# A four-layer graph network on one core: edge features kept in step order while the edge list is ranked, and row scatters moved between stages

## What was changed

- The edge features, the source node and the type of an edge lie together in one input (`edge_all`, rows of 66 numbers, 264 bytes). The 128 gathers of `rank_edges` fetch four such rows (1056 bytes) on each partition where they fetched 32 bytes. They land in a ring of four buffers; GpSimd copies the ends out of each buffer, and the SP queue writes each buffer (four steps) to `feat_d`.
- `edge_mlp` loads the features of a step from `feat_d` through the SP queue, for 14 of its 15 turns; the last turn still gathers them. ScalarE copies them into a dense buffer ahead of TensorE's transposes.
- `edge_mlp` issues 11 groups of row scatters, one per turn, in its first 11 turns. The first `attend` issues none (12 before), `update_nodes` 57 (55 before), `project_out` 24 (25 before).
- In `rank_edges` the x rows are gathered after the lanes, where they came before; the records are filled after 12 of the 26 lookups instead of 6; the row loads go through ScalarE's queue.
- In the first `make_tables` 8 row scatters come ahead of the first table row where 23 did; two follow each table row where one did, until the 48 are issued.

```
-MAKE_GROUPS, UPDATE_GROUPS, ROW_TURNS = 12, 55, 12
+MAKE_GROUPS, ROW_TURNS, UPDATE_GROUPS = 12, 11, 57
...
+EROW = ED + 2
+WIDE_N, WIDE_K = 4, 4
+KEPT_TURNS = 14
+KEPT = KEPT_TURNS * P
...
-    MAKE_AT = 6
+    MAKE_AT = 12
...
+        wide = S["X"].rearrange("p b f -> p (b f)")[:, 0:WIDE_N * WIDE_K * QE * EROW].rearrange("p (n k f) -> p n k f", n=WIDE_N, k=WIDE_K)
...
-                for u in range(2 * TURNS):
...
-                    if u == TURNS + MAKE_AT + 2:
-                        with sp.Fori(0, n) as t:
-                            sp.wait_ge(s_rec, t + 1)
-                            sp.dma_start(S["rec_d0"][:, bass.ds(t * P, P), :], rec[:, :, :]).then_inc(s_st, 16)
+                with sp.Fori(0, n) as t:
+                    hold(sp, s_got[0], wide_uses(t, 0) * (16 * WIDE_K))
+                    at = sp.value_load(store_at[0:1, 0:1], min_val=0, max_val=KEPT)
+                    for g in range(GROUPS):
+                        k = g % WIDE_N
+                        hold(sp, s_got[k], wide_uses(t, g) * (16 * WIDE_K))
+                        sp.dma_start(S["feat_d"][:, bass.ds(at + g * WIDE_K, WIDE_K), :], wide[:, k, :, :]).then_inc(s_kept[k], 16)
+                    sp.wait_ge(s_rec, t + 1)
+                    sp.dma_start(S["rec_d0"][:, bass.ds(t * P, P), :], rec[:, :, :]).then_inc(s_st, 16)
...
+                def copy_ends(t, g):
+                    k = g % WIDE_N
+                    hold(pool, s_got[k], wide_uses(t, g) * (16 * WIDE_K))
+                    ends = wide[:, k, :, :].bitcast(I32).rearrange("p k (s f) -> p (k s) f", f=EROW)[:, :, ED:EROW]
+                    pool.tensor_copy(got[:, g * WIDE_K:(g + 1) * WIDE_K, :].rearrange("p k (s f) -> p (k s) f", f=2), ends).then_inc(s_ends, 1)
+
+                for k in range(WIDE_N):
+                    pool.nop().then_inc(s_kept[k], 16)
                 with pool.Fori(0, n) as t:
                     hold(pool, s_idx, t + 1)
-                    for k in range(P):
-                        pool.indirect_dma_start(out=got[:, k, :], out_offset=None, in_=A["edge_sr"][:, :],
-                                                in_offset=bass.IndirectOffsetOnAxis(ap=edge_i[:, k:k + 1], axis=0)).then_inc(s_got, 16)
-                for b in range(NB):
-                    pool.indirect_dma_start(out=S["X"][:, b, :], out_offset=None, in_=A["x"][:, :],
-                                            in_offset=bass.IndirectOffsetOnAxis(ap=S["x_row"][:, b:b + 1], axis=0)).then_inc(s_x, 16)
+                    for g in range(GROUPS):
+                        k = g % WIDE_N
+                        if g >= WIDE_N:
+                            pool.wait_ge(s_ends, t * GROUPS + (g - WIDE_N + 1))
+                        hold(pool, s_kept[k], wide_uses(t, g) * 16)
+                        for j in range(WIDE_K):
+                            c = g * WIDE_K + j
+                            pool.indirect_dma_start(out=wide[:, k, j, :], out_offset=None, in_=A["edge_all"][:, :],
+                                                    in_offset=bass.IndirectOffsetOnAxis(ap=edge_i[:, c:c + 1], axis=0)).then_inc(s_got[k], 16)
+                        if g:
+                            copy_ends(t, g - 1)
+                    copy_ends(t, GROUPS - 1)
+                    pool.wait_ge(s_ends, (t + 1) * GROUPS)
                 pool.wait_ge(s_node, 16)
                 for b in range(NB):
                     pool.indirect_dma_start(out=steps1.lanes[:, b, :], out_offset=None, in_=S["node_d"][:, :],
                                             in_offset=bass.IndirectOffsetOnAxis(ap=S["lane_i"][:, b, 0:1], axis=0)).then_inc(s_loaded, 16)
+                for k in range(WIDE_N):
+                    hold(pool, s_kept[k], wide_uses(n, 0) * 16)
+                for b in range(NB):
+                    pool.indirect_dma_start(out=S["X"][:, b, :], out_offset=None, in_=A["x"][:, :],
+                                            in_offset=bass.IndirectOffsetOnAxis(ap=S["x_row"][:, b:b + 1], axis=0)).then_inc(s_x, 16)
...
+                def load_row(u):
+                    if u >= 2:
+                        act.wait_ge(s_rused, u - 1)
...
+                    load_row(t + 2)
...
+                act.wait_ge(s_nw, 1)
+                act.dma_start(S["node_d"].rearrange("(b p) f -> p b f", p=P), node_w[:, :, :], allow_slow_non_contiguous=True).then_inc(s_node, 16)
...
+        ROWS_FIRST = 8
...
-                    scattered.some(pool, 0, ROWS_N * HERE - NB)
+                    scattered.some(pool, 0, done)
                 for b in range(NB):
                     pool.wait_ge(s_row, b + 1)
                     pool.indirect_dma_start(out=tab[:, :], out_offset=bass.IndirectOffsetOnAxis(ap=S["lane_i"][:, b, 0:1], axis=0),
                                             in_=row[:, b % ROWS_OUT, :], in_offset=None).then_inc(s_scat[b % ROWS_OUT], 16)
                     if scattered:
-                        scattered.some(pool, ROWS_N * HERE - NB + b, 1)
+                        more = min(2, ROWS_N * HERE - done)
+                        scattered.some(pool, done, more)
+                        done += more
...
+        scattered = RowScatter(ph, S, A, MAKE_GROUPS, ROW_TURNS, 1)
+        dense = ph.sb("dense", [P, 2, QE, ED])
...
+                def load(t, q):
+                    k = q % RING_0
+                    sp.wait_ge(s_done[k], uses(t, q, RING_0))
+                    sp.dma_start(rec[:, k, :], S["rec_d0"][:, bass.ds(t * AQ + q, 1), :].rearrange("p a f -> p (a f)")).then_inc(s_rec[k], 16)
+
+                n, m = turns(sp), kept(sp)
+                def load_kept(t, q):
+                    load(t, q)
+                    sp.dma_start(feat[:, q % RING_0, :, :].rearrange("p s f -> p (s f)"),
+                                 S["feat_d"][:, bass.ds(t * AQ + q, 1), :].rearrange("p a f -> p (a f)")).then_inc(s_feat[q % RING_0], 16)
+
+                sp.wait_ge(scattered.cleared, 1)
+                with nc.Fori(0, ROW_TURNS, engines=[sp.engine], hint_back_edge=True) as t:
+                    hold(sp, scattered.stored[0], t * (16 * HERE))
+                    scattered.load_group(sp, 0, t)
+                    for q in range(AQ):
+                        load_kept(t, q)
+                with nc.Fori(ROW_TURNS, m, engines=[sp.engine], hint_back_edge=True) as t:
+                    for q in range(AQ):
+                        load_kept(t, q)
...
+                def rows(t, q):
+                    k = q % RING_0
+                    for s in range(QE):
+                        pool.indirect_dma_start(out=ring[:, k, s, :], out_offset=None, in_=S["tab0"][:, :],
+                                                in_offset=bass.IndirectOffsetOnAxis(ap=rec[:, k, R_SRC + s:R_SRC + s + 1], axis=0)).then_inc(s_g[k][s // 2], 16)
+
+                n, m = turns(pool), kept(pool)
+                with nc.Fori(0, ROW_TURNS, engines=[pool.engine], hint_back_edge=True) as t:
+                    for q in range(AQ):
+                        hold(pool, s_rec[q % RING_0], uses(t, q, RING_0) * 16)
+                        rows(t, q)
+                        if q == 1:
+                            hold(pool, scattered.loaded[0], (t + 1) * 48)
+                        if 1 <= q <= HERE:
+                            scattered.one(pool, 0, q - 1)
+                with nc.Fori(ROW_TURNS, m, engines=[pool.engine], hint_back_edge=True) as t:
+                    for q in range(AQ):
+                        hold(pool, s_rec[q % RING_0], uses(t, q, RING_0) * 16)
+                        rows(t, q)
+                with nc.Fori(0, far(pool), engines=[pool.engine], hint_back_edge=True) as t:
                     for q in range(AQ):
                         k = q % RING_0
...
-                        pool.indirect_dma_start(out=feat[:, k, :], out_offset=None, in_=A["edge_attr_64"][:, :],
-                                                in_offset=bass.IndirectOffsetOnAxis(ap=rec[:, k, R_QUAD:R_QUAD + 1], axis=0)).then_inc(s_feat[k], 16)
+                        hold(pool, s_rec[k], uses(t + m, q, RING_0) * 16)
+                        pool.indirect_dma_start(out=feat[:, k, :, :].rearrange("p s f -> p (s f)"), out_offset=None, in_=A["edge_all"][:, :],
+                                                in_offset=bass.IndirectOffsetOnAxis(ap=rec[:, k, R_QUAD:R_QUAD + 1], axis=0)).then_inc(s_far[k], 16)
+                        rows(t, q)
+                scattered.finish(pool)
...
+                def condense(t, q):
+                    hold(act, s_feat[q % RING_0], uses(t, q, RING_0) * 16)
+                    act.activation(dense[:, q % 2, :, :], feat[:, q % RING_0, :, 0:ED], ACT.Copy).then_inc(s_dense, 1)
...
-                        pe.wait_ge(s_feat[k], uses(t, q, RING_0) * 16)
+                        pe.wait_ge(s_dense, t * AQ + (q + 1))
                         pe.wait_ge(s_fT, t * AQ + (q + 1))
-                        pe.transpose(psT[k % 2][:, 0:P], feat[:, k, 0:P], S["ident"][:, :])
```

(87 more changed lines are left out.)

36 lines of the change are left out of this document (7 added, 29 removed).

## The program it belongs to

```
edge_index = jnp.stack([src, dst])
h = jnp.maximum(_layernorm(x, axis=-1), 0.0)
x = x + _L0_gnn_ref(h, edge_index, edge_attr_64, ...)
#   m_in = concatenate([h[src], h[dst], edge_attr]); m = relu(m_in @ eW1 + eb1) @ eW2 + eb2
#   agg = segment_sum(m, dst); h_upd = mlp(concatenate([h, agg])); layer_norm(h + h_upd)
h = jnp.maximum(_layernorm(x, axis=-1), 0.0)
x = x + _L1_gnn_ref(h, edge_index, edge_type_64, ...)
#   attention with 4 heads, softmax over the edges that share a dst, keys + 0.2 * rel_w[edge type]
h = jnp.maximum(_layernorm(x, axis=-1), 0.0)
x = x + _L2_gnn_ref(h, edge_index of 53125 edges, edge_attr_64, ...)
#   attention with 8 heads and edge features, summed over the edges that share a src
h = jnp.maximum(_layernorm(x, axis=-1), 0.0)
x = x + _L3_gnn_ref(h, edge_index, ...)
#   attention with one head, then LSTM gates
```

## Baseline

| | |
|---|---|
| median of 3 runs | 4174.51 us (4173.48 to 4179.36) |
| profiled execution, its own time | 4177.96 us |
| its span | 4176.1 us |
| PE busy | 2805.2 us, 67% |
| VectorE busy | 2920.8 us, 70% |
| ScalarE busy | 912.0 us, 22% |
| GpSimd busy | 2819.8 us, 68%, 2920 instructions |
| HBM read, written | 531.47 MB, 59.33 MB |

### One profiled run, no edit

How to read it: one execution, slowest core, us unless ns; L and a number is a source line. 1 busy time by engine, 2 the same in 40 slices (tenths; PEclk the granted TensorE clock), 3 DMA queues, 4 the chain that set the end, 5 groups by cost and what they waited for, 6 DMA issues and landing times. The chain is left out here.

```text
span 4176.1 us, 58057 instructions
## 1 busy us (share of the span) xinstructions
PE 2805.2 (67%) x13349; PEld 1608.8 (39%) x13349; DVE 2920.8 (70%) x6727; ACT 912.0 (22%) x2611; POOL 2819.8 (68%) x2920
## 2 busy tenths in 40 slices
PE   5244688888887999699989876888888851000007
PEld 4244332222222788355555543555555531000004
DVE  7597448888887334588888865777777775666664
ACT  0011111111111232344444421222222221000004
POOL 0477657777776677677777565777777726777772
PEclk8555799999999999899999988999999975555558
DMA  4135336666666333566667532666666624444441
GB/s 169 45 104 149 87 119 187 190 188 189 187 189 157 86 72 69 141 191 197 193 189 203 155 87 64 188 190 190 190 191 190 190 64 102 109 108 107 109 106 37
DMA packets 408902, 592.66 MB, mean 142 GB/s; under 512 B 263597, under 2 KB 270738, under 8 KB 407776
## 3 DMA queue, kind: packets, MB, share of 16 engines
q0 software_dynamic: 178464, 518.84, 45.0%
q1 hardware_dynamic: 229376, 71.64, 7.3%
q10 hardware_dynamic: 960, 0.92, 0.1%
HBM read 531.47 MB, written 59.33 MB: 141 GB/s over the span
## 5 line engine op out<-in xcount | busy, mean ns | idle before, releaser
L2081 POOL DMA_INDIRECT state<-tab,edge_rec x480 | 454.3, 946 | 158.2 <-issue 146.0
L1108 POOL DMA_INDIRECT edge_ring<-tab,edge_rec x480 | 461.0, 960 | 146.2 <-issue 142.3
L1721 PE MATMUL edge_psS<-edge_terms,ident 128*128 128x256 f32 x1936 | 480.6, 392 | 72.6 <-DVE edge_psS L1764 71.8
L1721 PEld LDWEIGHTS edge_psS<-edge_terms,ident 128*128 128x128 f32 x1936 | 359.2, 192 | 281.4 <-DVE edge_psS L1764 214.8
L1631 POOL DMA_INDIRECT state<-tab,edge_rec x360 | 341.9, 950 | 126.4 <-issue 109.1
L2253 PE MATMUL gate_psT<-ident,gate_hb 128*128 128x128 f32 x50 | 9.9, 286 | 614.0 <-ACT gate_hb L2214 614.0
L1631 POOL DMA_INDIRECT state<-tab,edge_feat x360 | 340.6, 946 | 109.7 <-issue 105.1
L1740 PE MATMUL edge_psX<-state,ident 128*128 128x512 f32 x720 | 352.7, 613 | 74.7 <-DMA state<-tab,edge_feat 67.6
L1170 DVE TENSOR_TENSOR edge_ring<-edge_psX,edge_ring 128x1024 f32<-128x1024 f32 x240 | 293.8, 1224 | 134.3 <-PE edge_psX L1151 84.1
L1795 DVE TENSOR_TENSOR edge_prod<-edge_psX,state 128x1024 f32<-128x1024 f32 x240 | 293.3, 1222 | 128.4 <-PE edge_psX L1740 128.0
L1142 PE MATMUL edge_psX<-state,ident 128*128 x720 | 368.8, 621 | 2.2 <-DVE edge_ring L1170 2.2
(11 more groups left out here) (441 smaller groups left out, 6185.1 us busy)
## 6 DMA issues: line engine op xcount, KB each, us to landing
sorted_d<-state SPq DMA_DIRECT2D x7, 2380.0 KB
state<-tab,edge_rec POOLq DMA_INDIRECT x840
state<-src_rows SPq DMA_DIRECT2D x26, 512.0 KB
state<-low_rows SPq DMA_DIRECT2D x26, 512.0 KB
edge_ring<-tab,edge_rec POOLq DMA_INDIRECT x600, 3.7
update_row_out<-in_edge_attr SPq DMA_DIRECT2D x55, 128.0 KB
edge_rec<-rec_d SPq DMA_DIRECT2D x364, 8.0 KB
state<-tab,edge_feat POOLq DMA_INDIRECT x360
```

The costliest lines, as they stand in the source:

```text
L1108: pool.indirect_dma_start(out=ring[:, k, s, :], out_offset=None, in_=S["tab0"][:, :], in_offset=bass.IndirectOffsetOnAxis(ap=rec[:, k, R_S ...
L1721: last = pe.matmul(so_far, S["ident"][:, :], terms[:, s, :], start=False, stop=(s == QE - 1), skip_group_check=True)
L2081: pool.indirect_dma_start(out=ring[:, k, s, :], out_offset=None, in_=S["tab3"][:, :], in_offset=bass.IndirectOffsetOnAxis(ap=rec[:, k, R_S ...
```

## On the chip

New time over old: 0.9967, so close to no change.

The kernel after took 4162.85 us (median of 11 runs, 4158.2 to 4166.07), the kernel before 4176.94 us (median of 11, 4173.22 to 4180.85). The ratio is 0.9967 with a 95% interval of 0.9957 to 0.9976: 14 us or 0.3% faster, which is clear of the spread but counts as the same time at a threshold of 2%, where 111 us were forecast. The spans of the profiled executions are 4161.4 and 4176.1 us.

The account below looks back on a forecast made before the run. GpSimd's issue stream was taken to bound the stages that change. The terms -66 -56 +8 -5 -8 +16 summed to -111 us, giving 4063 us, between 4030 and 4110.

Parts of the forecast that it names:

- GpSimd's issues bounded `edge_mlp`: edge_mlp: gathers at 1.28 us each, five per step, cost 6.4 us; with scatters 4.5 issues take 5.7 us.
- TensorE's 5.3 us as the floor: edge_mlp: without its idle time TensorE could run at about 5.3 us per step, VectorE similarly.
- The term was -66 us: edge_mlp: 685 us against about 755, so 70 saved, say 66 with coupling losses.
- priced at 6.4 us per step: edge_mlp: 8 of the steps were put at 6.4 us, after 88 at 5.7 and 24 at some 5.5.
- 56 of 60 us: First attend: it loses 48 issues at 1.26 us, 60 us if all count; 56 taken.
- a stretch near the end of the old stage: First attend: 32 issues in 40 us with scatters and without, VectorE from 77 to 83 instructions, read as issue-bound.
- +26.1 against +16: rank_edges: +16 us, with copies on GpSimd about 12 us and DMA engines perhaps saturated, delaying gathers and lookups.
- -12.3 against -8: First make_tables: table rows start 15 scatters earlier, perhaps -8 us.
- +8.5 against +8: update_nodes: it gains 8 scatters, +8 us.
- +0.4 against -5: project_out: it loses 4 scatters, -5 us.
- The way to a slower time that was priced: DMA saturates in rank_edges (+60 us), edge_mlp takes 6.5 us per step (+20 us): about 4194 us; slower given 0.04.
- both large terms: The savings forecast for edge_mlp, -66 us, and for the first attend, -56 us.

## Afterwards

### Why the prediction was wrong

The main cause: the change took 112 feature gathers from GpSimd in `edge_mlp` (and put 44 row scatters there) and 48 scatters in the first `attend`, and in both stages VectorE's chain lay directly under GpSimd's. VectorE's own chain needs 5.84 us per step of `edge_mlp` (48.3 us per turn with its boundary, where GpSimd had kept the turns at 50.5), and some 5.5 us per step of the first `attend`. With a piece of VectorE's work left out of both stages (one of the four accumulations of a step; half of the elements of the score reduction) the changed kernel fell from 4162.85 to 4094.98 us, `edge_mlp` from 757.6 to 729.9 us and the first `attend` from 691.5 to 655.3 us; in the old kernel the same cut was worth 2.2 us in `edge_mlp` and 12.2 in the first `attend`. With the 44 scatters taken out of the changed `edge_mlp`, its inner turns stayed at 48.2 us.

Step by step:

- The forecast said that GpSimd's issues bounded `edge_mlp`, at 6.4 us per step, and would leave 5.7 us with scatters and 5.5 without. That GpSimd's stream bounded it before was right, but only by 0.3 us per step. The step that failed is the next one: the forecast took TensorE's 5.3 us as the floor, which was about right for TensorE (5.3 us per step with the scatters and one accumulation of VectorE left out), and VectorE's as similar. VectorE is busy 5.25 us per step (two adds of 1.225 and four accumulations of 0.70), but each waits for the one ahead: with the gaps it is 5.84 us, and 1.4 us more in the step that crosses into the next turn. The forecast was 685 us for a stage put at about 755; it took 757.6 us, and 781.8 before. The term was -66 us and measured -24.2: 28.2 us less from the first add to the start of the last turn, 2.8 more in the last turn, 1.2 more ahead of the first add.
- The last turn, which still gathers, was priced at 6.4 us per step. It took 64.2 us from its first to its last add, where an ordinary turn takes 44.0 and the old kernel took 61.4 (with one stall of 13.7 us on the table rows). By the code SyncE now waits for the gathered features of a step before it loads the next record. The waits from 1272 to 1350 us fit that, ScalarE on SyncE's word and GpSimd on the record; no run took that wait out, and one stall of 7.6 us on the table rows is in the turn too:

```profile
ACT edge_dense L1212 <- SPq L912: 43.4, 7, 7.1
...
POOL edge_feat L1203 <- DMA edge_rec<-rec_d: 9.6, 6, 2.5
```

- The forecast let nearly all of the 48 scatters taken from the first `attend` count, 56 of 60 us; the term measured -13.3. That GpSimd bounded the turns with scatters was right, by a little: the median one took 45.2 us, what 36 issues at 1.255 us take, and 45.4 with half of VectorE's score reduction left out. The step that failed is the same as in `edge_mlp`, the chain under it: VectorE's 44.0 us per turn, which the old kernel already showed in its turns without scatters, and which is the median turn after the change. The start times of VectorE's product in two turns that follow each other show both, before and then after:

```profile
1947.72 1.22 DVE L1795 TENSOR_TENSOR edge_prod<-edge_psX,state 128x1024 f32<-128x1024 f32 x1
...
1992.91 1.22 DVE L1795 TENSOR_TENSOR edge_prod<-edge_psX,state 128x1024 f32<-128x1024 f32 x1
```

```profile
1985.03 1.22 DVE L1879 TENSOR_TENSOR edge_prod<-edge_psX,state 128x1024 f32<-128x1024 f32 x1
...
2029.03 1.22 DVE L1879 TENSOR_TENSOR edge_prod<-edge_psX,state 128x1024 f32<-128x1024 f32 x1
```

- The forecast was misled by a stretch near the end of the old stage, without scatters, with 32 issues in 40 us: it was read as a stage that runs as fast as GpSimd issues. There GpSimd was filling its ring of eight buffers ahead of the others. It issued its last gather 35 us before the stage ended:

```profile
2370.22 0.95 POOL L1631 DMA_INDIRECT edge_ring<-tab,edge_rec  x1 [0.30 <-issue]
2406.63 0.51 POOL L1242 MEMSET state<- 1x512 f32 x1 [35.47 <-POOLq L90]
```

- The Trainium skill (Perfetto Trace Analysis, Identifying the Most-Contended Engine) names the engine with the highest occupancy as the one to work on first. VectorE's was the higher of the two in both old stages: 579.6 against 502.9 us busy of 704.8 in the first `attend`, 627.6 against 574.7 of 781.8 in `edge_mlp`. The trace agrees for what was left after the change, where VectorE set the pace, and not for the old `edge_mlp`, where less work for VectorE gave 2.2 us: GpSimd's gaps of 0.30 us between issues are not in its busy time.
- In `rank_edges` the direction was right and the size too small, +26.1 against +16, and the reason was mostly another one. The forecast put the cost beyond the copies on DMA engines that the stores and wider rows load; with the 32 stores left out the stage was only 8.6 us shorter, and the gathers as slow. With 32-byte gathers and no copies on GpSimd, all stores in place, it was 19.5 us shorter: 69 gathers of 1056-byte rows took 1.25 us each to issue while VectorE built its one-hots (1.02 us for 32 bytes), and the copies took 10.5 us. That run was still 6.6 us longer than the old stage, with the old stage itself differing by 4 us between two runs. Its first gather came 5.9 us later in the stage, its gathers with their waits took 6.8 us more, and the rest of GpSimd's gathers 1.1 us less. The new order gave 5.0 us back: with the x gathers last, the next stage starts 9.4 us after GpSimd's last gather, where it took 14.4 us with the lanes last, because VectorE worked on for 11.9 us after GpSimd's last.
- The first `make_tables` (-12.3 against -8) gained somewhat more than reckoned and `update_nodes` (+8.5 against +8) came as reckoned: table rows start 21.5 us into the stage instead of 40.5, and `update_nodes` pays for eight scatters in full. In `project_out` four scatters fewer gave nothing (+0.4 against -5).
- The range, 4030 to 4110 us, was too narrow on the side of no gain, and the outcome, the same within 2%, had been given a chance of 0.04. The way to a slower time that was priced, saturated DMA engines and a ring of four that is too small, was not what held the gain back; a second floor in both large terms had no price.

### What to carry to other kernels

Before a wait is priced at its full length, find the next chain under it: take the start times of one instruction of each engine over several steps and look for the shortest step, which can already show the pace that is left when the wait is gone (5.84 us here, against an average of 6.3); leaving out a piece of the suspected engine's work, before and after, confirms it. A busy engine near the end of a stage may only be running ahead in its ring; the pace is that of the engine that consumes. Work taken from an engine in a stage that is bound by something else should go to where its room is: `update_nodes` took 8.5 us more with eight scatters more.

### What the runs showed of the hardware

- A GpSimd gather of 128 rows of 1056 bytes costs as much to issue as one of 32 bytes while VectorE is doing the lookups (1.006 us on average in both kernels, from 330 us on), and more while VectorE compares and multiplies bf16 tiles of 128x2048 (1.25 against 1.02 us, up to 290 us). It does so with the stores (DMA share 0.91) and without them (0.67). Between the two, from 290 to 330 us, VectorE runs scans of 128x416, and 19 gathers take 1.8 us each whatever their width. The Trainium skill (SBUF — State Buffer, Who interferes with whom) says that VectorE and GpSimd share a port pair, that a `tensor_tensor` with both inputs in SBUF contends with GpSimd's reads, and, as inferred, that it leaves the writing of descriptors alone. Here the slower wide gathers stand beside such `tensor_tensor` instructions and the narrow ones beside the same instructions are hardly slower; what lies behind this stays open, and no run took VectorE's work away there.
- When the new `rank_edges` ends with GpSimd's indirect DMAs, the next stage's first instruction comes 9.4 to 9.8 us after the last one ends on GpSimd, in all six runs with that order, with the DMA engines idle for most of it (their share is 0.07). It is not one figure for every stage: `update_nodes` and `project_out` also end with GpSimd's indirect DMAs, and there the next stage's first load is issued 9.1 and 5.5 us after the last one. The last x gather and the first instruction of the next stage, after the change:

```profile
461.88 0.95 POOL L566 DMA_INDIRECT state<-in_x,x_row  x1 [0.30 <-issue]
...
472.50 0.52 POOL L989 MEMSET make_last_row<- 1x512 f32 x1 [9.68 <-POOLq L94]
```

Where VectorE ends last, as it does in `edge_mlp` after the change, the next stage starts 1.3 us after it (1348.5 and 1349.8 us); why the two differ is not shown.
